# The upper half's q/k squares on GpSimd, and score 0 ahead of norms 3, in a DCT attention kernel

## The chip, the core and the metric

One core of a Trainium2 chip runs one launch of the kernel. The time is the device time of that launch in microseconds: 4558.13 us, the median of three runs (4554.15 to 4564.74). On the engines' names in the profile: PE is TensorE's matmul, PEld its weight load, ACT ScalarE, DVE VectorE, POOL GpSimd, SP SyncE, which here issues DMAs.

## The reference

The input x has shape (4, 256, 256, 64). It is group-normalised, turned by a two-dimensional DCT of 256x256, and then goes two ways: attention over channels inside each block of 8x8 coefficients, and two pointwise convolutions with gelu around a depthwise 3x3 one. The two results are blended with a coefficient map, turned back by the inverse DCT, and added to x. All is float32. The part that the change touches:

```python
q = _l2norm(split(x_tri @ Wq))
k = _l2norm(split(x_tri @ Wk))
v = split(x_tri @ Wv)
attn = jnp.einsum('bnhdm,bnhem->bnhde', q, k) * rescale[None, None]
attn = jax.nn.softmax(attn, axis=-1)
x0 = jnp.einsum('bnhde,bnhem->bnhdm', attn, v)
```

Each of q and k is divided by the root of the sum of its squares over the 64 positions of its block, per channel. There are 32 blocks to a strip of 8 rows.

## The kernel before

Three phases run one after another: forward (group norm and the DCT along the height), mix, and inverse (the inverse DCT along the height). The change lies in `mix_phase`.

**Periods.** The mix phase handles one strip of 8 rows of one of four images in a period: 16 strips x 4 images = 64 periods (`LAST`), plus three to drain. `periods` writes four periods out ahead, then loops over four at a time (`Fori`, index u), then writes out the last. Each engine has its own program with its own fixed order; only semaphores tie them. `live(n, lag)` says whether period n does the work of a strip that entered `lag` periods ago: dct, first convolution, q/k, scores and values belong to lag 0, the taps of the depthwise convolution to lag 1, the blend to lag 2, the turn back and the store to lag 3.

**The ring.** Three PSUM banks are handed round in the order of the list `RING`. TensorE fills one (`ring_tile` waits until the tile three places before was emptied), ScalarE empties it and counts `ring_emptied`. In that list q/k tiles stand as qk 0, qk 1, c2 2, qk 2, qk 3, c2 3, qk 4 to qk 7. So group j of the q/k matmuls (`q_and_k(n, j)`, tiles 2j and 2j+1, both banks asked for ahead of the first matmul) starts when: for j = 1, qk 1 is emptied; for j = 2, qk 3; for j = 3, qk 4 (and c2 3).

**q, k and norms.** xd holds the strip's spectrum, 64 channels on each half of the partitions. A q/k group makes 4 pairs of blocks for each half: matmuls of 64x128 (L843), the lower half h = 0 into one bank, the upper half h = 1 into the other. ScalarE reads each bank twice (L598 to L600): a copy to qk and a square to sq. TensorE then sums the squares over positions with `norms(n, j)` (L864; 32 matmuls, shown as 64 records), after `emptied(n, "qk", 2 * j + 1)`. `score(n, part)` multiplies q by k from qk, part 0 for pairs 0 to 7, part 1 for the rest (L877).

**Behind it.** ScalarE's next operation after the last q/k square is `conv_gelu(n, 0)` (L607), which frees the accumulator in PSUM for VectorE's taps (L704, then eight of L700). VectorE's order is: nine taps of the first half, four taps of the second, `bound_norm` (L709), tap, `invert_norm` (L714), tap, `pack_scores` (L720), three taps, `shift_logits` (L726 to L734), `make_probs` (to L748). Of these the first nine taps run ahead of the q/k stretch, since they wait for `conv_gelu(n-1, 1)` alone. ScalarE's root, `turn`, `left_scores`, `inverse` and the exponential come between. TensorE's `project` (L939) waits for the probabilities; then comes the next period's dct (L824), c1 (L832), and q/k. Two c2 matmuls of older strips (L853) stand between the q/k groups j = 0 and 1, and 1 and 2.

**GpSimd** runs `add_x(n, 0)` (L516), `add_p(n, 1, 2)` (L524), `spread_rk` (L528), `add_p(n, 0, 1)`, `add_x(n, 1)` and the eight steps of `blend` (L536, L539), in this order.

**SyncE** loads the next spectrum rows y after the dct, stores z, and at u == 2 loads coef (512 KB in each of two DMAs).

In the prediction q/k groups are numbered 1 to 4 for j = 0 to 3; norms, squares and c2 keep the code's numbers.

Of the kernel before, what the change touches and what calls it, by code (L numbers as in the profile page):

```python
# [45 lines left out]
TAPS = 9  # L46
LAST = STRIPS * B


# [229 lines left out]
def mix_phase(nc, y_dram, z_dram, w, psum):  # L279
    with ExitStack() as ctx:  # L280
# [3 lines left out]
        def sem(name):  # L284
            return ctx.enter_context(nc.semaphore("m_" + name))
# [51 lines left out]
        p_done = sem("p_done")  # L337
        u_done = sem("u_done")
        norm_full = sem("norm_full")
        norm_used = sem("norm_used")  # L340
# [25 lines left out]
        def at(n, per, c):  # L366
            if isinstance(n, int):
                return per * n + c
            s, u = n
            assert per * 4 + c > 0  # L370
            return s * (4 * per) + (per * u + c)

# [12 lines left out]
        def tiles_before(n, pos):  # L385

            if isinstance(n, int):
                return sum(0 <= m - lag < LAST for m in range(n + 1) for q, lag in enumerate(RING_LAG)
                           if m < n or q < pos)
            s, u = n  # L390
            return s * (4 * len(RING)) + (tiles_before(40 + u, pos) - 40 * len(RING))

# [4 lines left out]
        def bank_freed(n, *tile):  # L397
# [8 lines left out]
            value = tiles_before(spot // RING_LEN, spot % RING_LEN) + 1  # L406
            return value if isinstance(n, int) else n[0] * (4 * len(RING)) + (value - 40 * len(RING))

# [14 lines left out]
        def periods(eng, body):  # L423

            for n in range(4):
                body(n)
            with eng.Fori(1, LAST // 4) as s:
                for u in range(4):
                    body((s, u))
# [3 lines left out]
        with nc.Block() as block:  # L433
            @block.sync
            def _(sp):
# [18 lines left out]
                def strip_of(n, ahead):  # L454
# [3 lines left out]
                    s, u = n  # L458
                    return s + (u + ahead) // B, (u + ahead) % B

# [26 lines left out]
                def period(n):  # L487
                    u = n % 4 if isinstance(n, int) else n[1]
                    if u == 2 and live(n, 2):
# [7 lines left out]
                load_y(0, 0)  # L497
                for n in range(4):
                    period(n)
                with sp.Fori(1, LAST // 4 - 1) as s:  # L500
                    for u in range(4):
                        period((s, u))
                for n in range(LAST - 4, LAST + 3):
                    period(n)
# [3 lines left out]
            def _(pool):  # L508
# [10 lines left out]
                def add_p(n, i, lag):  # L519
# [4 lines left out]
                    nc.gpsimd.tensor_tensor(part, part, xc[:, rows], ALU.add).then_inc(u_done, 1)  # L524

                def spread_rk(n):
                    wait(pool, rnorm_ready, n, 1, 1)
# [13 lines left out]

                def period(n):
                    if live(n, 1):
                        add_x(n, 0)
# [7 lines left out]
                    if live(n, 2):  # L552
                        if isinstance(n, int):
                            pool.wait_ge(coef_loaded, (n - 2) // B * 32 + 32)
                        else:
                            pool.wait_ge(coef_loaded, n[0] * 32 + (n[1] - 2) // B * 32 + 32)
                        for q in range(4):
# [6 lines left out]
            def _(act):  # L564
# [29 lines left out]
                def q_and_k(n, j):  # L594
                    for h in range(2):
                        bank = ring_bank("qk", 2 * j + h).rearrange("p (t c) -> p t c", t=4)
                        act.wait_ge(ring_full, tile_done(n, "qk", 2 * j + h))
                        nc.scalar.activation(qk[:, 4 * j:4 * j + 4, h, :], bank, ACT.Identity)  # L598
                        nc.scalar.activation(sq[:, 4 * j:4 * j + 4, h, :], bank, ACT.Square  # L599
                                             ).then_inc(ring_emptied, 1)  # L600

# [196 lines left out]
            def _(pe):  # L798
# [57 lines left out]
                def norms(n, j):  # L856

                    if j == 0:
                        wait(pe, low_used, n, 4, -8)
                    emptied(n, "qk", 2 * j + 1)  # L860
                    for t in range(4 * j, 4 * j + 4):
# [82 lines left out]
                def period(n):  # L944
# [11 lines left out]
                    if live(n, 0):  # L956
                        q_and_k(n, 2)
                        norms(n, 1)
                        q_and_k(n, 3)
                        norms(n, 2)  # L960
                        norms(n, 3)
                        score(n, 0)
                    if live(n, 3):
# [196 lines left out]
```

## Time and profile before

| | |
|---|---|
| median of three runs | 4558.13 us |
| profiled execution, whole | 4561.5 us |
| its span, first to last instruction | 4559.8 us |
| TensorE busy | 3830.7 us |
| VectorE busy | 2700.7 us |
| ScalarE busy | 2507.5 us |
| GpSimd busy | 1330.9 us |
| mean granted clock of TensorE | 0.894 |

The forward phase ends at about 630 us, the inverse phase begins at about 4046 us; the mix phase lies between. The granted clock is a share of 2.4 GHz; 0.50 is 1.2 GHz. Views used are: the page, the waits (who waited for whom), the timeline (instructions in order of time, merged), and windows (busy time of each engine in a stretch).

### The profile page before, as it was taken

The page shows a single profiled execution, that of the slowest core. Times are in us where ns is not written, and L with a number is a line of the kernel's source. Part 1 is how long each engine was busy: PE and PEld are TensorE (multiplying, and loading weights), DVE is VectorE, ACT ScalarE, POOL GpSimd, SP SyncE. Part 2 cuts the span into 40 slices and gives each one's busy share as a digit, 9 for nine tenths or more (in the row PEclk, how much of TensorE's full clock was granted, in tenths as well). Part 3 has the DMA queues.
Part 4 walks back from the last instruction along what each step waited for, and adds up shares of the span by engine and source line. Part 5 has one row for each costly group of instructions (what it writes and reads, how often), then busy time and mean ns, then how long its engine had stood idle before and what let it go on. Part 6 is the DMA issues. An engine that isn't in the chain of part 4 may idle for free. (4 is left out here: it accounts for less than half of the span.)

```text
span 4559.8 us, 160482 instructions
## 1 busy us (share of the span) xinstructions
PE 3830.7 (84%) x69392; PEld 2444.1 (54%) x69392; DVE 2700.7 (59%) x3200; ACT 2507.5 (55%) x3977; POOL 1330.9 (29%) x869
## 2 busy tenths in 40 slices
PE   4779757888888888888888888888888888869998
PEld 2334335666566656665656656666656566533333
DVE  5665425666655666555666655666656666636666
ACT  2445435666566666566666656566666666622322
POOL 0000002434433434333434333333434343420000
PEclk9899878888898889898888888888898988889999
DMA  6576322222222222232222222222222222169999
GB/s 244 225 274 261 127 84 46 44 60 48 54 56 54 54 46 62 44 65 44 53 49 58 45 61 58 45 61 46 57 52 54 49 59 45 42 223 404 404 404 361
DMA packets 738225, 515.15 MB, mean 113 GB/s; under 512 B 610464, under 2 KB 612640, under 8 KB 727328
## 3 DMA queue, kind: packets, MB, share of 16 engines
q1 hardware_dynamic: 694048, 370.88, 29.6%
q10 hardware_dynamic: 34816, 67.12, 3.8%
q0 software_dynamic: 8704, 67.11, 3.6%
q8 instruction: 568, 9.31, 0.9%
q14 instruction: 89, 0.73, 0.0%
HBM read 303.19 MB, written 201.85 MB: 111 GB/s over the span
## 5 line engine op out<-in xcount | busy, mean ns | idle before, releaser
L700 DVE SCALAR_TENSOR_TENSOR psum<-m_h,m_tap_w,psum 128x1024 f32<-128x1024 f32 x1024 | 1314.6, 1284 | 29.4
L704 DVE TENSOR_SCALAR psum<-m_h,m_tap_w 128x1024 f32<-128x1024 f32 x128 | 164.1, 1282 | 1158.1 <-ACT m_xc L607 1158.1
L516 POOL TENSOR_TENSOR m_xc<-m_xc,m_xd 128x1024 f32<-128x1024 f32 x128 | 301.9, 2358 | 1124.6 <-ACT m_xc L607 1124.5
L524 POOL TENSOR_TENSOR m_hi<-m_hi,m_xc 128x1024 f32<-128x1024 f32 x128 | 303.4, 2370 | 756.8 <-ACT m_hi L570 756.8
L1042 PE MATMUL psum<-i_z_sb,i_idct_h 128*128 128x512 f32 x1024 | 457.2, 600 | 57.2 <-DMA i_z_sb<-z_dram 57.2
L274 PE MATMUL psum<-f_xn,f_dct_h 128*128 128x512 f32 x1024 | 448.4, 601 | 12.8 <-ACT f_xn L234 12.8
L843 PE MATMUL psum<-m_wqk,m_xd 64*128 64x128 f32 x4096 | 315.8, 297 | 125.9 <-ACT m_sq L599 125.9
L843 PEld LDWEIGHTS psum<-m_wqk,m_xd 64*128 64x128 f32 x4096 | 265.3, 198 | 285.0 <-ACT m_sq L599 236.2
L824 PE MATMUL psum<-m_dct_w,m_y_st 128*128 128x128 f32 x2560 | 333.8, 295 | 96.1 <-issue 61.7
L598 ACT ACTIVATE m_qk<-psum 128x512 f32<-128x512 f32 x512 | 307.3, 600 | 188.5 <-PE psum L843 188.5
L824 PEld LDWEIGHTS psum<-m_dct_w,m_y_st 128*128 128x128 f32 x2560 | 321.7, 209 | 103.6 <-issue 99.1
L939 PEld LDWEIGHTS psum<-m_wp,m_probs 32*32 32x32 f32 x16384 | 245.1, 106 | 226.1 <-issue 225.9
L1042 PEld LDWEIGHTS psum<-i_z_sb,i_idct_h 128*128 128x128 f32 x1024 | 190.6, 191 | 323.8 <-issue 321.6
L1077 ACT ACTIVATE i_x_sb<-i_x_sb,offset,gain 128x1024 f32<-128x1024 f32 x128 | 151.8, 1233 | 361.5 <-DMA i_x_sb<-x 361.5
L274 PEld LDWEIGHTS psum<-f_xn,f_dct_h 128*128 128x128 f32 x1024 | 197.3, 193 | 260.9 <-issue 260.9
L539 POOL TENSOR_TENSOR m_z<-m_z,m_hi 128x512 f32<-128x512 f32 x256 | 325.4, 1271 | 20.1
L536 POOL TENSOR_TENSOR m_z<-m_z,m_coef 128x512 f32<-128x512 f32 x256 | 325.6, 1272 | 7.7 <-DVE m_z L760 7.7
L864 PE MATMUL psum<-m_block_ones,m_sq 128*32 128x2 f32 x16384 | 208.0, 179 | 121.1 <-ACT m_sq L599 91.0
L939 PE MATMUL psum<-m_wp,m_probs 32*32 32x64 f32 x16384 | 287.2, 217 | 26.6 <-DVE m_probs L748 23.9
L599 ACT ACTIVATE m_sq<-psum 128x512 f32<-128x512 f32 x512 | 309.1, 604 | 0.0
L893 PE MATMUL psum<-m_ident,m_z 128*128 128x128 f32 x1024 | 241.0, 415 | 77.5 <-ACT m_zt L570 58.9
L926 PE MATMUL psum<-m_xd,m_wts 128*128 128x512 f32 x512 | 290.9, 650 | 0.0
(86 smaller groups left out, 5863.0 us busy)
## 6 DMA issues: line engine op xcount, KB each, us to landing
m_y_st<-y_dram SPq DMA_DIRECT2D x256, 320.0 KB, 5.4
f_x_sb<-x POOLq DMA_DIRECT2D x32, 2048.0 KB, 15.4
y_dram<-f_y_sb SPq DMA_DIRECT2D x64, 1024.0 KB, 7.0
z_dram<-m_out SPq DMA_DIRECT2D x256, 256.0 KB, 3.9
i_z_sb<-z_dram SPq DMA_DIRECT2D x256, 256.0 KB, 8.8
i_x_sb<-x SPq DMA_DIRECT2D x128, 512.0 KB, 12.0
result<-i_o_sb ACTq DMA_DIRECT2D x128, 512.0 KB, 7.4
m_coef<-coef SPq DMA_DIRECT2D x32, 512.0 KB, 6.4
```

The lines of the kernel that those rows point to most:

```text
L274: last = nc.tensor.matmul(psum[:, bank, :], dct_h[:, k, m * P:(m + 1) * P], xn[:, t % 2, g, k, :], start=(k == 0), stop=(k == 1))
L516: nc.gpsimd.tensor_tensor(part, part, rows_view(xd[par(n, 1)], 4 * i, 4), ALU.add).then_inc(p_done, 1)
L524: nc.gpsimd.tensor_tensor(part, part, xc[:, rows], ALU.add).then_inc(u_done, 1)
L536: nc.gpsimd.tensor_tensor(z[:, :, part], z[:, :, part], coef[:, :, part], ALU.mult).then_inc(z_step, 1)
L539: nc.gpsimd.tensor_tensor(z[:, :, part], z[:, :, part], hi[par(n, 2)][:, :, part], ALU.add).then_inc(z_step, 1)
L598: nc.scalar.activation(qk[:, 4 * j:4 * j + 4, h, :], bank, ACT.Identity)
L599: nc.scalar.activation(sq[:, 4 * j:4 * j + 4, h, :], bank, ACT.Square).then_inc(ring_emptied, 1)
L700: nc.vector.scalar_tensor_tensor(out=conv_acc, in0=rows, scalar=tap_w[:, t:t + 1], in1=conv_acc, op0=ALU.mult, op1=ALU.add).then_inc(tap_s ...
L824: last = nc.tensor.matmul(bank[:, m * W + q:(m + 1) * W:2], y_st[:, q, row].rearrange("p g c -> p (g c)"), dct_w[:, q, :], start=True, sto ...
L843: last = nc.tensor.matmul(banks[h][:, t * P:(t + 1) * P], xd[par(n, 0)][r, 2 * pair:2 * pair + 2].rearrange("p w k -> p (w k)"), qk_w[r, : ...
L939: last = nc.tensor.matmul(bank[r, m * C:(m + 1) * C], probs[r, 8 * j + m].rearrange("p s e -> p (s e)"), wp[r, :], start=True, stop=True)
L1042: last = nc.tensor.matmul(psum[:, 2 * (n % 4) + q, :], idct_h[:, k, m * P:(m + 1) * P], z_sb[:, slot, k, q, :], start=(k == 0), stop=(k == 1))
```

## The change

ScalarE's square of the upper half's banks goes away; it keeps their copy, which now releases the bank, and both operations for the lower half. GpSimd gets four new multiplications a period, each reading 128x512 of the copy twice and writing the upper half of sq; they stand first in its period. A new semaphore `squared` counts them, and each norms group waits for its own count besides the lower bank. In TensorE's order the first half of the scores now stands ahead of norms 3. The constant `UNROLL` stands for the 4 that was written out (in the other places too, `at`, `tiles_before`, `tile_done`, `strip_of`, the coef counts, with the same values).

```diff
@@ mix_phase: names
+UNROLL = 4
...
         u_done = sem("u_done")
+        squared = sem("squared")
...
-            for n in range(4):
+            for n in range(UNROLL):
                 body(n)
-            with eng.Fori(1, LAST // 4) as s:
-                for u in range(4):
+            with eng.Fori(1, LAST // UNROLL) as s:
+                for u in range(UNROLL):
                     body((s, u))
@@ GpSimd
+                def square(n, j):
+
+                    part = qk[:, 4 * j:4 * j + 4, 1, :]
+                    pool.wait_ge(ring_emptied, tile_done(n, "qk", 2 * j + 1))
+                    nc.gpsimd.tensor_tensor(sq[:, 4 * j:4 * j + 4, 1, :], part, part, ALU.mult).then_inc(squared, 1)
...
                 def period(n):
+                    if live(n, 0):
+                        for j in range(4):
+                            square(n, j)
                     if live(n, 1):
                         add_x(n, 0)
@@ ScalarE, q_and_k
-                        nc.scalar.activation(qk[:, 4 * j:4 * j + 4, h, :], bank, ACT.Identity)
-                        nc.scalar.activation(sq[:, 4 * j:4 * j + 4, h, :], bank, ACT.Square
-                                             ).then_inc(ring_emptied, 1)
+                        copied = nc.scalar.activation(qk[:, 4 * j:4 * j + 4, h, :], bank, ACT.Identity)
+                        if h:
+                            copied.then_inc(ring_emptied, 1)
+                        else:
+                            nc.scalar.activation(sq[:, 4 * j:4 * j + 4, h, :], bank, ACT.Square
+                                                 ).then_inc(ring_emptied, 1)
@@ TensorE, norms
-                    emptied(n, "qk", 2 * j + 1)
+                    emptied(n, "qk", 2 * j)
+                    wait(pe, squared, n, 4, j + 1)
@@ TensorE, period
                         norms(n, 2)
+                        score(n, 0)
                         norms(n, 3)
-                        score(n, 0)
```

## Rows read from the trace of the kernel before

**Rows 1.** The page, part 1: an engine's busy us (share of the span) xinstructions

```profile
PE 3830.7 (84%) x69392; PEld 2444.1 (54%) x69392; DVE 2700.7 (59%) x3200; ACT 2507.5 (55%) x3977; POOL 1330.9 (29%) x869
```

**Rows 2.** The page, part 5: groups; busy us, mean ns | idle before, releaser

```profile
L599 ACT ACTIVATE m_sq<-psum 128x512 f32<-128x512 f32 x512 | 309.1, 604 | 0.0
```

**Rows 3.** Waits, 700 to 3900 us: waiter <- releaser: us in total, times, longest

```profile
DVE psum L704 <- ACT m_xc L607: 1141.1, 63, 24.4
...
PEld psum L843 <- ACT m_sq L599: 224.3, 168, 2.0
...
POOL m_diag_rk L528 <- DVE m_rnorm L714: 148.5, 61, 4.7
```

**Rows 4.** Timeline of one q/k stretch: start us, us, engine, operation [idle before <-releaser]

```profile
2044.76 1.16 PE L843 MATMUL psum<-m_wqk,m_xd 64*128 64x128 f32 x16
...
2045.95 0.60 ACT L598 ACTIVATE m_qk<-psum 128x512 f32<-128x512 f32 x1 [0.49 <-PE psum L843]
2046.44 0.59 ACT L599 ACTIVATE m_sq<-psum 128x512 f32<-128x512 f32 x1
...
2047.40 0.62 ACT L599 ACTIVATE m_sq<-psum 128x512 f32<-128x512 f32 x1
...
2048.07 1.16 PE L843 MATMUL psum<-m_wqk,m_xd 64*128 64x128 f32 x16 [1.09 <-ACT m_sq L599]
...
2049.16 0.71 PE L864 MATMUL psum<-m_block_ones,m_sq 128*32 128x2 f32 x64
...
2051.38 1.16 PE L843 MATMUL psum<-m_wqk,m_xd 64*128 64x128 f32 x16 [0.45 <-ACT m_sq L599]
...
2053.70 1.16 PE L843 MATMUL psum<-m_wqk,m_xd 64*128 64x128 f32 x16 [0.53 <-ACT m_sq L599]
...
2056.82 1.06 ACT L607 ACTIVATE m_xc<-psum 128x1024 f32<-128x1024 f32 x1
...
2057.91 1.29 DVE L704 TENSOR_SCALAR psum<-m_h,m_tap_w 128x1024 f32<-128x1024 f32 x1 [15.85 <-ACT m_xc L607]
```

**Rows 5.** Timelines of GpSimd around that stretch, and of period 1 up to TensorE

```profile
2041.90 1.27 POOL L539 TENSOR_TENSOR m_z<-m_z,m_hi 128x512 f32<-128x512 f32 x1
...
2057.95 2.36 POOL L516 TENSOR_TENSOR m_xc<-m_xc,m_xd 128x1024 f32<-128x1024 f32 x1 [14.79 <-ACT m_xc L607]
...
711.41 1.05 POOL L528 TENSOR_TENSOR m_diag_rk<-m_rnorm,m_eye 128x512 f32<-128x512 f32 x1 [4.72 <-DVE m_rnorm L714]
...
712.52 1.22 PE L885 MATMUL psum<-m_diag_rk,m_ones 128*128 128x512 f32 x1 [3.53 <-POOL m_diag_rk L528]
```

**Rows 6.** Windows, gelu L607 to end of L748, three periods: length, engines' busy us, PEclk, DMA

```profile
2007.16:2028.29 21.13, 19.12 (x480) 13.62 (x480) 18.39 (x22) 12.24 (x19) 5.88 (x4) 0.80 0.21 53
2056.82:2079.23 22.41, 20.40 (x479) 14.51 (x480) 18.50 (x22) 12.24 (x19) 5.89 (x4) 0.70 0.20 49
2115.89:2136.57 20.68, 18.36 (x480) 13.27 (x480) 18.40 (x22) 12.13 (x19) 5.89 (x4) 0.86 0.22 54
```

**Rows 7.** Timeline behind the gelu of 2007.16

```profile
2013.42 0.22 DVE L709 TENSOR_SCALAR m_norm<-psum 128x64 f32<-128x64 f32 x1
...
2021.21 1.88 PE L853 MATMUL psum<-m_xc,m_wts 128*128 128x512 f32 x4
```

**Rows 8.** Windows: q/k stretches without and with hitch; dct up to c1, twice

```profile
2044.76:2056.82 12.06, 8.68 (x261) 6.35 (x260) 0.00 (x0) 9.70 (x19) 0.00 (x0) 1.00 0.34 57
1992.12:2007.16 15.04, 10.15 (x261) 7.72 (x260) 0.00 (x0) 9.70 (x19) 0.00 (x0) 0.83 0.84 154
2035.80:2040.37 4.57, 4.57 (x48) 4.57 (x41) 4.46 (x4) 2.99 (x5) 4.41 (x4) 1.00 0.01 2
2092.35:2099.43 7.08, 7.08 (x40) 7.08 (x41) 0.65 (x1) 2.39 (x4) 1.62 (x2) 0.62 0.01 2
```

**Rows 9.** Timelines: TensorE's pauses inside norms 1 and ahead of a dct

```profile
2002.69 0.50 PE L864 MATMUL psum<-m_block_ones,m_sq 128*32 128x2 f32 x23 [2.35 <-issue]
...
2092.35 2.92 PE L824 MATMUL psum<-m_dct_w,m_y_st 128*128 128x128 f32 x12 [4.73 <-issue]
```

More of the change, by code:

```diff
@@ L369, in at @@
             s, u = n
-            assert per * 4 + c > 0
-            return s * (4 * per) + (per * u + c)
+            assert per * UNROLL + c > 0
+            return s * (UNROLL * per) + (per * u + c)
         def wait(eng, sem_, n, per, c):
@@ L390, in tiles_before @@
             s, u = n
-            return s * (4 * len(RING)) + (tiles_before(40 + u, pos) - 40 * len(RING))
+            return s * (UNROLL * len(RING)) + (tiles_before(40 + u, pos) - 40 * len(RING))
         def tile_done(n, *tile):
@@ L406, in bank_freed @@
             value = tiles_before(spot // RING_LEN, spot % RING_LEN) + 1
-            return value if isinstance(n, int) else n[0] * (4 * len(RING)) + (value - 40 * len(RING))
+            return value if isinstance(n, int) else n[0] * (UNROLL * len(RING)) + (value - 40 * len(RING))
         def ring_bank(*tile):
@@ L458, in strip_of @@
                     s, u = n
-                    return s + (u + ahead) // B, (u + ahead) % B
+                    return s * (UNROLL // B) + (u + ahead) // B, (u + ahead) % B
                 def load_y(n, ahead):
@@ L487, in period @@
                 def period(n):
-                    u = n % 4 if isinstance(n, int) else n[1]
+                    u = (n if isinstance(n, int) else n[1]) % B
                     if u == 2 and live(n, 2):
@@ L497, in _ @@
                 load_y(0, 0)
-                for n in range(4):
+                for n in range(UNROLL):
                     period(n)
-                with sp.Fori(1, LAST // 4 - 1) as s:
-                    for u in range(4):
+                with sp.Fori(1, LAST // UNROLL - 1) as s:
+                    for u in range(UNROLL):
                         period((s, u))
-                for n in range(LAST - 4, LAST + 3):
+                for n in range(LAST - UNROLL, LAST + 3):
                     period(n)
@@ L555, in period @@
                         else:
-                            pool.wait_ge(coef_loaded, n[0] * 32 + (n[1] - 2) // B * 32 + 32)
+                            pool.wait_ge(coef_loaded, n[0] * (UNROLL // B * 32) + ((n[1] - 2) // B * 32 + 32))
                         for q in range(4):
```

## The prediction

> **What bounds the kernel now.** I read the page's busy shares first: TensorE, the busiest, stands at 84% [rows 1], so shares alone decide nothing. Among the costliest groups are ScalarE's squares L599, 512 of 0.60 us [rows 2]. The waits of the mix phase (700 to 3900 us; it runs 64 periods) say where it hurts [rows 3]. VectorE's largest, 1141 us ahead of its tap L704, ends with ScalarE's gelu L607, and TensorE's weight loads for the q/k matmuls wait 224 us for L599.
>
> The timeline puts these in one chain. One period, gelu to gelu, is 2056.82 - 2007.16 = 49.66 us [rows 4, 6]. After the gelu comes VectorE's stretch, up to the probabilities L748: three of them took 21.13, 22.41 and 20.68 us [rows 6]. TensorE then projects and does dct and c1. From its first q/k matmul at 2044.76 to the next gelu pass 12.06 us, in which VectorE is 0.00 busy, TensorE 8.68 and ScalarE 9.70 [rows 8]. VectorE has then been idle for 15.85 us, until the gelu [rows 4]. What this stretch gains, the period gains, as long as the others keep their length.
>
> **Within the stretch**, ScalarE and TensorE take turns. Copies and squares last 0.60 but start 0.48 to 0.49 apart (2045.95, 2046.44, and 2047.40 two steps on). The upper square of group 1 ends at 2047.40 + 0.62 = 2048.02, and TensorE's q/k group 2 starts at 2048.07; groups 3 and 4 start at 2051.38 and 2053.70, each ending a wait for L599 [rows 4]. Below, time counts from 2044.76.
>
> **The change, part by part.** ScalarE loses four squares a period, a step of 0.48 us each. An upper bank is now free after its copy. With the rows' own steps [rows 4]:
> - Group 1: copy at 1.19, lower square 1.68, upper copy 2.16 to 2.76. Group 2 starts at 2.81, not 3.31: 0.5 gained.
> - Group 2: its matmuls take TensorE to 3.90 (a step of 1.09, from 2048.07 to 2049.16), ScalarE starts at 4.00, and its upper copy ends at 5.57. TensorE meanwhile does norms 0 and c2 3. Norms 0 steps 0.64 or so (its record lasts 0.71); two c2 matmuls together last 1.88 and one matmul of this size about 1.02, so one c2 steps 0.86 [rows 7]. Without a wait for norms 0, TensorE is free at 3.90 + 0.64 + 0.86 = 5.40 and the bank at 5.62. Group 3 starts at 5.62 to 5.75, not 6.62: 0.9 to 1.0 gained so far.
> - Group 3: its lower square, which stays on ScalarE, frees group 4's bank. Group 4 starts 2.32 later, as before: 7.94 to 8.07, not 8.94.
> - Group 4: behind it copy, square, copy and then the gelu, one step fewer: 0.48 gained.
> Sum: 1.35 to 1.45 us in an ordinary period, 12.06 becoming about 10.7.
>
> **What GpSimd adds** is four multiplications of 128x512. The trace has none with one operand twice; the nearest are 1.27 us (a blend, 128x512, strided), 1.05 (L528, 128x512, broadcast operands) and half of a 128x1024 addition, 2.36 / 2 = 1.18 [rows 5]. I take 1.2, between the ends 1.05 and 1.27. The hand-over costs 0.07 us from ScalarE (the gelu ends at 2057.88, L516 starts at 2057.95) and 0.06 to TensorE (711.41 + 1.05 = 712.46, the matmul starts at 712.52) [rows 4, 5]. Square 0 ends at 2.83 + 1.2 = 4.03 and norms 0 starts at 4.1, so TensorE is free for group 3 at 4.1 + 0.64 + 0.86 = 5.60 (with 1.27: 5.67) where the bank allows 5.62. Square 1 ends at 5.64 + 1.2 = 6.84, norms 1 runs from 6.9 to 7.6, ahead of the bank at 7.94. Square 2 holds norms 2 until about 9.8, for which nobody on the path waits. I take 0.05 off: **1.35 us**.
>
> Is GpSimd free? Its last blend starts at 2041.90 and lasts 1.27, its first square is ready at 2047.6: 4.4 us of cover [rows 5]. Behind the squares in its queue stand add_x, add_p and spread_rk. Square 3 runs from about 10.8 to 12.0 while add_x could start at 11.75: 0.3 us late. spread_rk (L528) already waits 148.5 / 61 = 2.4 us for VectorE's reciprocal [rows 3], so the delay ends there; the c2 matmuls that read add_x's result start at 2021.21, 14 us behind the gelu [rows 7]. SyncE's queue isn't touched. TensorE gets one more wait instruction ahead of each norms group, with the matmuls behind it; I price them at nothing beyond the waits just counted.
>
> **The move of score 0** ahead of norms 3 fills TensorE's wait for square 3. With it norms 3 ends at about 13.0, or 2.4 us behind the gelu's start, and bound_norm reads it 2013.42 - 2007.16 = 6.26 behind that start [rows 6, 7]. Without it the pair would end with score 0 at 14.3, 1.3 us later and still 2.6 us ahead of bound_norm at 10.65 + 6.26 = 16.9; behind that hang ScalarE's root and all that empties the transposes' banks. Value: 0.
>
> **Periods with a hitch.** In one period of four (load_coef runs at u == 2, so in 16 of 64) the stretch is longer: 15.04 us, with a DMA share of 0.84 against 0.34 [rows 8]. Norms 1 stops in its middle for 2.35 us with no releaser [rows 9]. I read this as TensorE's instructions arriving late behind the coef and y loads. If they arrive at a fixed time, being there 0.9 us sooner gives nothing and only the last 0.48 stays. Between the ends 16 x 0.48 and 16 x 1.35 I take the lower, since those loads don't move.
>
> **Sum:** 48 x 1.35 + 16 x 0.48 = 65 + 8 = 73 us. The profiled execution took 4561.5 us (span 4559.8), 3.4 above the median 4558.1. It becomes 4488.5, and the median 4485. This case's own range: from 48 x 1.2 + 8 = 66 saved to 64 x 1.45 = 93, so 4465 to 4492.
>
> **A rule that speaks against it.** GpSimd's addition of 128x1024 took 2.36 us [rows 5]. The Trainium skill (GPSIMD Engine Reference, Section 3.1) gives some 2.6 cycles an element at 1.2 GHz for two operands, by estimate 1.11 us for 512 elements besides dispatch, and calls VectorE the engine for such work. The trace agrees with the size; but both engines are idle in this stretch, so the advice changes no term.
>
> **Rivals.**
> A. *The clock in VectorE's stretch.* At a granted clock of 0.80, 0.70 and 0.86 it lasted 21.13, 22.41 and 20.68 us [rows 6]; scores and k norms come later from a slow TensorE. Fewer pauses among the q/k groups could leave all at 20.7, against a mean of 21.4: 64 x 0.7 = 45 us less, 4440. Or the new pause before norms 2 makes all 22.4: 64 x 1.0 = 64 more, 4549. For the first: TensorE's idle time in the q/k stretch falls from 12.06 - 8.68 = 3.4 us to about 2.0. Against both: its wait behind the root stays.
> B. *Square 3 and VectorE's first tap exclude each other.* They overlap by some 0.35 us. If the tap had to wait, 64 x 0.35 = 22 us: 4507. Against: L704 and L516 start 0.04 us apart and keep 1.29 and 2.36 us [rows 4, 5]. The Trainium skill (SBUF — State Buffer, Section "SBUF: two separate sides") has such a lock between GpSimd and VectorE operations with two SBUF inputs; a tap reads only one.
> C. *Only ScalarE's last step is saved.* If a square with its hand-overs takes 2.1 us or more, norms 0 holds c2 3 and group 3 at their old places, and the change does only part of what it says: 64 x 0.48 = 31 us, 4527. The 2.36 us of L516 would be that price; half its size speaks against it.
> D. *Slower.* Behind a pause of 4.73 us TensorE's dct up to c1 took 7.08 us at a clock of 0.62, not 4.57 at 1.00 [rows 8, 9]. If the new order of pauses put half speed (1.2 of 2.4 GHz) on the dct of every period, that costs 64 x 2.51 = 161 us and gives 4646; it decides from 73 / 2.51 = 29 periods of 64. Against: scores, idct, low and project lie between the norms and the dct.
>
> **How the numbers follow.** Forecast 0.56; A's better side 0.12, its worse side 0.08; B 0.10; C 0.10; D 0.04. About 0.2% (9 us) can be told from no change. Faster holds all but D and half of A's worse side, 0.92; same 0.04; slower 0.04. The range from 4438 to 4530 takes in A's better side, B and C, and leaves out A's worse side, D and some tails.
>
> **What would show it.** Right: first q/k matmul to gelu 10.7 us in ordinary periods and 14.6 where it was 15.04; squares on GpSimd of 1.1 to 1.3 us; ScalarE busy 256 x 0.60 = 154 us less; VectorE's stretch still 21.4 in the mean. Wrong: norms 0 or 1 waiting for GpSimd long enough to hold groups 3 or 4; the hitch moved or grown; half speed in other parts of the period.

## The result: 1.8% faster, and the profile after

The changed kernel took 4476.5 us in the median of four runs (4470.1 to 4479.8) against 4557.4 before (four runs), a ratio of 0.9819 with a 95% interval from 0.9802 to 0.9836. The prediction was 4485 us in a range from 4438 to 4530. The profiled execution took 4475.4 us with a span of 4473.7.

The page, part 1 and rows of part 5, for the changed kernel ([rows 1, 2] answer to them). GpSimd has 256 new squares; ScalarE is 2507.5 - 2390.3 = 117 us less busy.

```profile
PE 3807.9 (85%) x69392; PEld 2431.9 (54%) x69392; DVE 2698.9 (60%) x3200; ACT 2390.3 (53%) x3721; POOL 1594.0 (36%) x1125
...
L718 DVE TENSOR_SCALAR psum<-m_h,m_tap_w 128x1024 f32<-128x1024 f32 x128 | 164.1, 1282 | 1078.3 <-ACT m_xc L621 1078.3
...
L532 POOL TENSOR_TENSOR m_sq<-m_qk 128x512 f32<-128x512 f32 x256 | 266.5, 1041 | 834.8 <-ACT m_qk L609 834.8
```

The waits of the mix phase, 700 to 3900 us, changed kernel (us in total, times, longest), beside [rows 3]. The q/k matmuls of groups 2 and 3 wait for the copy L609 where they waited for the square; the norms' matmuls wait 23 us in all for GpSimd; spread_rk keeps its 2.4 us.

```profile
DVE psum L718 <- ACT m_xc L621: 1078.3, 65, 22.8
...
POOL m_diag_rk L536 <- DVE m_rnorm L728: 150.0, 63, 4.6
...
PEld psum L857 <- ACT m_qk L609: 136.0, 124, 1.5
...
DVE m_logits L734 <- ACT m_left_s L634: 81.4, 62, 2.5
...
PE psum L879 <- POOL m_sq L532: 23.0, 54, 0.7
```

The timeline of one q/k stretch of the changed kernel, as [rows 4] is of before:

```profile
2067.65 1.16 PE L857 MATMUL psum<-m_wqk,m_xd 64*128 64x128 f32 x16
...
2068.84 0.60 ACT L609 ACTIVATE m_qk<-psum 128x512 f32<-128x512 f32 x1 [0.48 <-PE psum L857]
2069.34 0.59 ACT L613 ACTIVATE m_sq<-psum 128x512 f32<-128x512 f32 x1
2069.82 0.60 ACT L609 ACTIVATE m_qk<-psum 128x512 f32<-128x512 f32 x1
...
2070.47 1.16 PE L857 MATMUL psum<-m_wqk,m_xd 64*128 64x128 f32 x16 [0.60 <-ACT m_qk L609]
2070.50 1.04 POOL L532 TENSOR_TENSOR m_sq<-m_qk 128x512 f32<-128x512 f32 x1 [11.75 <-ACT m_qk L609]
2071.59 0.71 PE L879 MATMUL psum<-m_block_ones,m_sq 128*32 128x2 f32 x64
...
2073.29 1.16 PE L857 MATMUL psum<-m_wqk,m_xd 64*128 64x128 f32 x16
...
2075.62 1.16 PE L857 MATMUL psum<-m_wqk,m_xd 64*128 64x128 f32 x16 [0.50 <-ACT m_sq L613]
...
2078.26 1.04 ACT L621 ACTIVATE m_xc<-psum 128x1024 f32<-128x1024 f32 x1
...
2078.47 1.04 POOL L532 TENSOR_TENSOR m_sq<-m_qk 128x512 f32<-128x512 f32 x1 [1.29 <-ACT m_qk L609]
...
2079.34 1.29 DVE L718 TENSOR_SCALAR psum<-m_h,m_tap_w 128x1024 f32<-128x1024 f32 x1 [21.64 <-ACT m_xc L621]
```

Counted from the first line, groups 2, 3 and 4 start at 2.82, 5.64 and 7.97 us and the gelu at 10.61. Before it was 3.31, 6.62, 8.94 and 12.06. Norms 0 starts at 3.94, right behind group 2. The last GpSimd square (2078.47 to 2079.51) lies over the first 0.17 us of the first tap, which keeps its 1.29 us; so it is in all sixty periods of the table.

Two windows of the changed kernel, an ordinary stretch and one with the hitch, beside [rows 8] (length, busy us of PE, PEld, DVE, ACT, POOL, clock, DMA share, GB/s):

```profile
2067.65:2078.26 10.61, 8.71 (x258) 6.32 (x257) 0.00 (x0) 7.86 (x15) 3.12 (x3) 1.00 0.39 65
2164.76:2179.23 14.47, 10.63 (x287) 8.13 (x294) 0.00 (x0) 7.87 (x16) 3.12 (x3) 0.84 0.86 160
```

The ordinary stretch is 1.45 us shorter, the one with the hitch is not. The table has the same reading for every kernel: the sixty periods from the fourth on, read off the timelines; the q/k stretch from the first q/k matmul to the gelu, VectorE's stretch from the gelu's start to the end of L748 (L762 here). Each ratio is to runs of the kernel before on the same chip.

| kernel | q/k stretch, median | q/k stretch, each fourth period, mean | VectorE's stretch, mean | ratio to before |
|---|---|---|---|---|
| before | 12.07 | 14.43 | 21.39 | 1 |
| changed | 10.65 | 14.50 | 21.23 | 0.9819 |
| e1, squares alone | 10.64 | 14.70 | 21.28 | 0.9819 |
| e2, move alone | 12.07 | 13.96 | 21.70 | 1.0018 |
| e3, small coef, before | 12.07 | 12.13 | 21.25 | 0.9913 |
| e4, small coef, changed | 10.61 | 10.61 | 21.35 | 0.9703 |
| e5, last square only | 11.59 | 13.42 | 21.54 | 0.9953 |
| e6, double squares | 12.47 | 14.28 | 21.56 | 1.0087 |
| e7, groups 2, 3 whole | 9.68 | 14.14 | 21.74 | 0.9791 |
| e9, y before coef | 10.64 | 14.26 | 21.32 | 0.9839 |
| e11, both scores ahead | 10.64 | 14.37 | 23.60 | 1.0127 |
| e12, three engines | 9.29 | 14.25 | 22.08 | 0.9728 |
| e13, both of these | 9.29 | 12.01 | 24.80 | 1.0061 |
| e14, VectorE instead | 10.62 | 14.54 | 21.40 | 0.9822 |

In e7 "groups 2, 3" are j = 2 and 3, the last two.

### The profile page after: what moved, and what is told of

It reads as the page before. It is cut to its first block and busy times, and to the rows that moved or that the text cites. A ratio compares the mean times of both kernels' runs of the same rounds, so it can differ in the third digit from the quotient of the medians.

```text
span 4473.7 us, 160872 instructions
## 1 busy us (share of the span) xinstructions
PE 3807.9 (85%) x69392; PEld 2431.9 (54%) x69392; DVE 2698.9 (60%) x3200; ACT 2390.3 (53%) x3721; POOL 1594.0 (36%) x1125
## 3 DMA queue, kind: packets, MB, share of 16 engines
q8 instruction: 564, 9.24, 0.9%
## 5 line engine op out<-in xcount | busy, mean ns | idle before, releaser
L532 POOL TENSOR_TENSOR m_sq<-m_qk 128x512 f32<-128x512 f32 x256 | 266.5, 1041 | 834.8 <-ACT m_qk L609 834.8
L609 ACT ACTIVATE m_qk<-psum 128x512 f32<-128x512 f32 x512 | 307.4, 600 | 225.0 <-PE psum L857 225.0
```

Source lines behind the costliest of these rows:

```text
L609: copied = nc.scalar.activation(qk[:, 4 * j:4 * j + 4, h, :], bank, ACT.Identity)
```

## Experiments: the two parts apart

**e1, the squares alone.**

```diff
-                        score(n, 0)
                         norms(n, 3)
+                        score(n, 0)
```

> The changed kernel with score 0 back behind norms 3; the squares stay on GpSimd. Theory 1 (the gain is ScalarE's four steps in the q/k stretch, the move is worth nothing): 4474 to 4482 us against 4476 of the changed kernel, stretch from first q/k matmul to gelu 10.6 us in ordinary periods, bound_norm still 6.25 us behind the gelu. Theory 2 (the move matters, because norms 3 otherwise keeps TensorE waiting for square 3 and puts score 0 and the transposes 1.3 us later): the pack_scores wait or bound_norm grows, 0.3 us a period or more, 4495 us and up.

Measured: 4482.3 us, ratio 0.9819 (0.9796 to 0.9843) to before on the same chip, the very ratio of the whole change. The q/k stretch is 10.64 us and bound_norm still comes 6.25 us behind the gelu. Theory 1 holds; the gain is the squares'. Between the gelu and the last score matmul the move only exchanges one idle time of TensorE for another. In e1 it waits there for other engines 1.72 us a period and stands without a releaser 0.77 us; in the changed kernel it is 0.27 and 2.09 us. The last score matmul ends 9.8 us behind the gelu in both. The score matmuls' pauses without a releaser in e1, against 85.8 us in 53 in the changed kernel (shown with e11):

```profile
PE psum L892 <- issue: 38.7, 39, 1.9
```

What these pauses are is read below, with the hitch.

**e2, the move alone**, made in the kernel before: the same line moved the other way.

> The kernel before with only score 0 ahead of norms 3; all squares on ScalarE. Theory 1: TensorE fills 1.5 us of waiting for ScalarE's last square with score 0, which nobody on the path wants early, so 4552 to 4562 us, no change from 4557; q/k stretch 12.07 us. Theory 2: some of the 81 us that the change brought come from here, 4540 or less. Theory 3 (clock: one pause less among the norms keeps TensorE at full speed longer): VectorE's stretch falls from 21.39 us in the mean to 21.2 or less, about 10 us, 4547.

Measured: 4576.8 against 4567.4 us on this chip, ratio 1.0018 (1.0003 to 1.0033). No gain from the move, so theory 2 falls, and so does theory 3: VectorE's stretch is 21.70 us, 0.31 longer than before. There, shift_logits' wait for k norms is 27.3 us in 39 periods where it was 14.8 in 19, with a clock in the stretch of 0.79 as before; that is 12.5 of the 20 us by which VectorE's stretches grew. The hitch stretches are shorter, 13.96 us, with group 4 at half speed in two of the fifteen and not in eight. If anything the move alone costs some 8 us; together with the squares no cost of it can be told (0.9819 with it and without).

**e5, only the last square.**

```diff
-                        for j in range(4):
-                            square(n, j)
+                        square(n, 3)
...
-                        if h:
+                        if h and j == 3:
                             copied.then_inc(ring_emptied, 1)
...
-                    emptied(n, "qk", 2 * j)
-                    wait(pe, squared, n, 4, j + 1)
+                    emptied(n, "qk", 2 * j + (j < 3))
+                    if j == 3:
+                        wait(pe, squared, n, 1, 1)
```

> The changed kernel, but only the upper square of the last q/k group (j = 3) is on GpSimd; the others are back on ScalarE and release their bank. Theory 1 (each of three squares on the path is one step of 0.48 us): ordinary stretches 12.07 - 0.48 = 11.59 us, 23 to 31 us less than before, ratio 0.993 to 0.995. The remaining 0.97 us of an ordinary period then belongs to the squares of groups j = 0 and 1, which let TensorE start its next group sooner. Rival (all of the gain is the gelu behind the last square): 10.6 us, ratio 0.982.

Measured: ratio 0.9953 (0.9940 to 0.9965), 21 us, and a median stretch of 11.59 us, exactly one step of 0.48 less. The other 0.97 us of an ordinary period come from groups 1 and 2 releasing their banks sooner. The gain in time is just under the 23 to 31 us that were expected; VectorE's stretch read 21.54, 0.15 us longer than before, for a reason that no row shows.

## Experiments: how long GpSimd may take, and who else could square

**e6, each square done twice.**

```diff
+                    nc.gpsimd.tensor_tensor(sq[:, 4 * j:4 * j + 4, 1, :], part, part, ALU.mult).then_inc(half_squared, 1)
+                    wait(pool, half_squared, n, 4, j + 1)
                     nc.gpsimd.tensor_tensor(sq[:, 4 * j:4 * j + 4, 1, :], part, part, ALU.mult).then_inc(squared, 1)
```

> The changed kernel with each of GpSimd's squares done twice in a row (2.1 us with the wait between instead of 1.04). Worked through from the first q/k matmul: norms 0 starts at 5.0 instead of 3.94, c2 3 at 5.65, group 3 at 6.5 instead of 5.64, group 4 at 8.85 instead of 7.97. Theory 1 (the hand-over lies 0.3 us under the point where it would hold TensorE, and above that costs one for one): ordinary stretches 11.5 us, 42 us more than the changed kernel, ratio 0.991. Rival (GpSimd's length doesn't matter in this stretch, TensorE has other slack): 10.65 us, ratio 0.982. Rival (GpSimd's queue then delays add_x and what is behind it): VectorE's stretch grows too.

Measured: ratio 1.0087 (1.0065 to 1.0110), slower than before, where 0.991 was expected. The timeline of one period of e6 on TensorE:

```profile
1951.96 1.16 PE L860 MATMUL psum<-m_wqk,m_xd 64*128 64x128 f32 x16
...
1957.01 0.71 PE L882 MATMUL psum<-m_block_ones,m_sq 128*32 128x2 f32 x64 [1.07 <-POOL m_sq L535]
...
1958.71 1.16 PE L860 MATMUL psum<-m_wqk,m_xd 64*128 64x128 f32 x16
...
1961.04 1.16 PE L860 MATMUL psum<-m_wqk,m_xd 64*128 64x128 f32 x16 [0.50 <-ACT m_sq L616]
...
1963.77 1.03 PE L882 MATMUL psum<-m_block_ones,m_sq 128*32 128x2 f32 x64 [1.56 <-POOL m_sq L535]
```

Norms 0 waits 1.07 us for GpSimd, and group 3 starts at 6.75, 0.25 later than worked out. This period's stretch is 11.72 us, close to the 11.5 expected. Of the 45 ordinary periods thirty read so. But nine read 13.2 to 13.3 us, with a granted clock of 0.84 to 0.87 from the first q/k matmul to the gelu, and six 14.7 us, with 0.68: there TensorE, after these longer pauses, goes down to half speed inside the q/k stretch. (So the table's median, 12.47, lies between two groups.) One of each kind, as windows:

```profile
1210.17:1223.46 13.29, 9.62 (x197) 6.55 (x196) 0.00 (x0) 7.85 (x15) 6.19 (x6) 0.87 0.30 52
1319.58:1334.23 14.65, 12.12 (x260) 8.87 (x260) 0.00 (x0) 7.86 (x16) 6.23 (x6) 0.68 0.32 60
```

In the changed kernel none of the 45 does. So past its hidden length a longer square costs time once as a wait, 1.1 us a period, and in a third of the periods a second time by the clock. The hitch periods hardly change (14.28).

**e7, both halves of the last two groups on GpSimd.** ScalarE only copies for j = 2 and 3; GpSimd squares 128x1024 at once.

```diff
+WHOLE = (2, 3)
...
+                    if j in WHOLE:
+                        whole = qk[:, 4 * j:4 * j + 4].rearrange("p t h c -> p (t h c)")
+                        pool.wait_ge(ring_emptied, tile_done(n, "qk", 2 * j + 1))
+                        nc.gpsimd.tensor_tensor(sq[:, 4 * j:4 * j + 4].rearrange("p t h c -> p (t h c)"),
+                                                whole, whole, ALU.mult).then_inc(squared, 1)
+                        return
...
-                        if h:
+                        if h or j in WHOLE:
```

> The changed kernel with both halves' squares of the last two q/k groups (j = 2, 3) on GpSimd as one multiplication of 128x1024 each (about 2.1 us). Theory 1: the lower square of j = 2 no longer holds the bank of j = 3 (0.4 us), and one more step falls away ahead of the gelu (0.48): ordinary stretches 9.75 us, 0.9 less; norms 3 then ends some 3.3 us behind the gelu, still inside the 6.25 to bound_norm. 43 to 51 us less than the changed kernel, ratio 0.971. Rival (norms late: bound_norm more than 6.3 us behind the gelu, VectorE's stretch longer): ratio 0.982 or more. Rival (GpSimd late for spread_rk, so that k norms and shift_logits wait): VectorE's stretch over 21.4.

Measured: ratio 0.9791 (0.9772 to 0.9810). The q/k stretch did what was worked out, 9.68 us against 9.75, but VectorE's stretch grew by 0.5 us to 21.74. Of 48 x 0.97 + 16 x 0.36 = 52 us only 0.0028 x 4560 = 13 came through, give or take 12 by the two intervals; the two profiled spans differ by 11.6 us. It isn't bound_norm, which stays 6.27 us behind the gelu; the waits of e7 in the mix phase show pack_scores:

```profile
DVE m_logits L741 <- ACT m_left_s L641: 111.7, 62, 2.8
...
POOL m_diag_rk L543 <- DVE m_rnorm L735: 98.7, 63, 3.8
```

pack_scores waits 111.7 us where it waited 81.4 in the changed kernel (1.8 against 1.3 a period). Norms 3, then the transposes of `turn`, then score 1 and left_s come later relative to the gelu: the last score matmul ends 10.25 us behind it, not 9.76, which is the 0.5 us. GpSimd's 98.7 us of waiting for the reciprocal show that spread_rk is still not the late one.

**e14, VectorE in GpSimd's place** for the upper squares; GpSimd's square goes away (not shown below), and VectorE runs its own between the first nine taps and the next.

```diff
+                def square_high(n, j):
+                    part = qk[:, 4 * j:4 * j + 4, 1, :]
+                    dve.wait_ge(ring_emptied, tile_done(n, "qk", 2 * j + 1))
+                    nc.vector.tensor_tensor(sq[:, 4 * j:4 * j + 4, 1, :], part, part, ALU.mult).then_inc(squared, 1)
```

> The change with VectorE in GpSimd's place: the upper squares on VectorE, lower ones on ScalarE, GpSimd without squares. Theory 1 (the stretch is set by ScalarE's steps and the banks; a square of 1.04 us on GpSimd is already hidden): ordinary stretches 10.6 us, ratio 0.981 to 0.984, no better than GpSimd, though a square takes about 0.7 us. Rival (GpSimd's hand-over still costs some tenths): stretches 10.3 or less, ratio 0.977. Rival (square 3 delays VectorE's first tap): VectorE's stretch longer by 0.2 us.

Measured: ratio 0.9822 (0.9799 to 0.9845), stretch 10.62 us. A square of 0.69 us instead of 1.04 brings nothing: ScalarE and the banks set the stretch. Nor does square 3 delay the first tap, which starts 1.08 us behind the gelu here and in the changed kernel. VectorE's stretch reads 21.40 us here and 21.23 there, with no cause that the rows show.

**e12, three engines.** GpSimd squares the lower halves, VectorE the upper ones, ScalarE only copies. Of the edit, ScalarE's and TensorE's parts; VectorE's function is that of e14.

```diff
-                        copied = nc.scalar.activation(qk[:, 4 * j:4 * j + 4, h, :], bank, ACT.Identity)
-                        if h:
-                            copied.then_inc(ring_emptied, 1)
-                        else:
-                            nc.scalar.activation(sq[:, 4 * j:4 * j + 4, h, :], bank, ACT.Square
-                                                 ).then_inc(ring_emptied, 1)
+                        nc.scalar.activation(qk[:, 4 * j:4 * j + 4, h, :], bank, ACT.Identity).then_inc(ring_emptied, 1)
...
-                    emptied(n, "qk", 2 * j)
                     wait(pe, squared, n, 4, j + 1)
+                    wait(pe, squared_high, n, 4, j + 1)
```

> All squares off ScalarE: GpSimd squares the lower halves, VectorE (idle in this stretch) the upper ones, ScalarE only copies; order of scores as changed. Worked through: group 2 at 2.33, group 3 at 4.9, group 4 at 6.75, gelu at 8.9. Theory 1 (the stretch follows ScalarE's steps until TensorE's own work bounds it): ordinary stretches 8.9 us, 1.7 less than the changed kernel; the hitch periods gain little because their instructions arrive at a fixed time; ratio 0.965 to 0.970. Rival (as with groups 2 and 3 whole on GpSimd, where the norms and with them the turn and pack_scores fell behind the gelu and VectorE's stretch grew by 0.5 us): stretches 8.9, but VectorE's 21.7 or more, ratio 0.972 to 0.976.

Measured: 4438.5 us, ratio 0.9728 (0.9705 to 0.9752), the fastest of all that do the whole computation, 41 us below the change by the ratios and 30 by the two profiled spans. The stretch is 9.29 us instead of 8.9, and VectorE's stretch 22.08: the rival was right, and by the same wait as in e7:

```profile
DVE m_logits L736 <- ACT m_left_s L630: 127.9, 63, 3.7
```

Here the last score matmul ends 10.7 us behind the gelu. Between the two TensorE waits for other engines 0.04 us a period, and stands without a releaser 2.66 us.

## Experiments: the hitch in every fourth period

**e3 and e4, small coef loads**, in the kernel before and in the changed one. They leave out seven of eight rows of each coef load after the first strip, so the blend's values are wrong at the same cost.

```diff
+                        rows = K if isinstance(n, int) and n < 4 else 1
-                        sp.dma_start(coef[half * C:(half + 1) * C],
-                                     w["coef"][bass.ds(s * K + half * P, K), :]...
+                        sp.dma_start(coef[half * C:(half + 1) * C, 0:rows],
+                                     w["coef"][bass.ds(s * K + half * P, rows), :]...
```

> The kernel before, but after the first strip each coef load brings one row of eight (64 KB instead of 512 KB in each of two DMAs); the other rows keep old values, so the blend uses wrong coefficients at the same cost. Theory 1 (the hitch in every fourth period is TensorE's instructions coming late behind the coef and y loads): the long q/k stretches (14.43 us in the mean) fall to 12.1, which is 16 x 2.35 = 38 us, 4519 us or a little less. Rival (the hitch belongs to TensorE's place in its program, whatever the loads do): unchanged, 4557.

> The changed kernel with the same small coef loads. In the changed kernel the long stretches read 14.50 us, no shorter than before, while ordinary ones fell by 1.45. Theory 1 (the hitch ends when the instructions arrive, at a fixed time, so it eats what was gained ahead of it): without it every stretch is 10.65, 16 x 3.85 = 62 us less than the changed kernel, 4415 us, and the change is then worth 64 x 1.45 = 93 us plus some 10 of VectorE's stretch, about 104 against e3. Rival: the change's squares delay these periods by themselves (GpSimd late there): the long stretches stay above 12 us.

Measured: ratio 0.9913 (0.9886 to 0.9940), 44 us in the medians where 38 were expected, and 0.9703 (0.9676 to 0.9730). The windows of the stretches that had the hitch, first e4, then e3:

```profile
2147.05:2157.66 10.61, 9.14 (x273) 6.63 (x273) 0.00 (x0) 7.86 (x16) 3.12 (x3) 1.00 0.72 136
```

```profile
2186.70:2198.77 12.07, 8.85 (x261) 6.46 (x260) 0.00 (x0) 9.71 (x20) 0.00 (x0) 0.99 0.63 120
```

Without the heavy loads the hitch is gone in both (three of e3's fifteen such periods keep a pause of 0.7 to 0.8 us), and the change is then worth 4523.2 - 4427.2 = 96 us, a ratio of 0.9703 / 0.9913 = 0.979, against 81 us with it and 104 expected. That the coef load causes the hitch is shown.

Where the hitch stands in the changed kernel:

```profile
2171.51 0.43 PE L879 MATMUL psum<-m_block_ones,m_sq 128*32 128x2 f32 x30
2175.04 0.69 PE L879 MATMUL psum<-m_block_ones,m_sq 128*32 128x2 f32 x34 [3.10 <-issue]
2175.66 2.08 PE L857 MATMUL psum<-m_wqk,m_xd 64*128 64x128 f32 x16
```

Over the fifteen such periods of each profile, it ends 10.44 us (10.37 to 10.66) behind the first q/k matmul before and 10.53 (10.24 to 10.83) after, though TensorE came to it at 7.19 us and not at 8.22 (9.32 in three of them). So its end hardly moves. The last line shows a second loss: group 4 takes 2.08 us where 1.16 is normal, at half speed. That befell twelve of the fifteen periods in the changed kernel (one more in part) and eight before (one more in part).

**What TensorE waits for there** can be read from the DMA packets. One queue, q8, carries packets of the kind `instruction`, of 16 KB each. The changed kernel has 564 of them, 9.24 MB. The only engine with enough instructions for that is TensorE, whose 69,392 matmuls and as many weight loads make 67 bytes each. The pause above lasts from 2171.94 to 2175.04. These are the queues from 2166 to 2172.3, then from 2172.3 to 2173.8 (packets, MB, share of the 16 DMA engines):

```profile
q1 hardware_dynamic: 2701, 1.31, 115.0%
```

```profile
q1 hardware_dynamic: 1264, 0.32, 126.9%
q8 instruction: 1, 0.02, 5.5%
```

The first window has no instruction packet; the second has the one of 2172.42 to 2173.73, and TensorE goes on 1.31 us after its end. So it is in each of the fifteen hitches of either kernel: such a packet starts 7.5 to 8.0 us behind the first q/k matmul, and TensorE resumes 1.3 to 1.7 us after its end. With the small coef loads the same packet starts at 5.3 to 6.2 us (e3) and 4.0 to 4.7 us (e4). The hitch is thus the wait for TensorE's instructions, which come late while coef is loaded, at the same time in both kernels. When a packet was asked for, no row shows, and so not how the load delays it.

Nor is the hitch the only one. From 700 to 3900 us in the changed kernel TensorE has 122 pauses of over 0.5 us without a releaser. All of them end 1.2 to 1.9 us behind the end of an instruction packet, though there is only one packet in 5.8 us. They stand mostly among norms and scores, whose matmuls are so short that 64 of them, with their loads, take 0.71 us.

**e9, y before coef.**

```diff
-                    if u == 2 and live(n, 2):
-                        load_coef(n)
                     if live(n, -1):
                         sp.wait_ge(ring_full, tile_done(n, "dct", 4))
                         load_y(n, 1)
+                    if u == 2 and live(n, 2):
+                        load_coef(n)
```

> The changed kernel; in every fourth period SyncE issues the y load first and the coef load behind it. Theory 1 (the hitch is TensorE's instructions queued behind coef and y together, inside norms 1): the coef transfers move some 6 us later, the hitch moves behind norms 1 or shrinks, the long stretches fall from 14.5 towards 10.65; up to 62 us less, ratio 0.968 to 0.980. Rival (the total of the two loads decides, whatever their order): long stretches stay at 14.5, ratio 0.982.

Measured: ratio 0.9839 (0.9815 to 0.9863), hitch stretches 14.26 us. The order hardly matters; the rival holds. The instruction packet starts at 7.1 to 8.5 us here.

## Experiments: the scores

**e11, both halves of the scores ahead of norms 3.**

```diff
                         score(n, 0)
+                        emptied(n, "qk", 7)
+                        settle()
+                        score(n, 1)
                         norms(n, 3)
                     if live(n, 3):
                         turn(n)
-                    if live(n, 0):
-                        score(n, 1)
-                    if live(n, 3):
                         inverse(n)
```

> The changed kernel with both halves of the scores ahead of norms 3 (TensorE first waits until the last upper bank is copied); the turn and the inverse then follow each other. Theory 1 (the move of score 0 was worth nothing because pack_scores hangs on score 1, behind the turn, not on score 0): VectorE's wait of pack_scores for ScalarE's left_s, 81 us in 62 periods (1.3 each), falls to 0.1 to 0.4, VectorE's stretch from 21.2 to about 20.1, 50 to 75 us less than the changed kernel, ratio 0.966 to 0.971. Rival (norms 3 now comes 1.4 us later and bound_norm, root and turn with it): bound_norm over 6.3 us behind the gelu, ratio 0.98 or more.

Measured: 4618.4 us, ratio 1.0127 (1.0103 to 1.0151). My theory missed altogether; the rival had the direction, not the size. The timeline of e11 on TensorE and VectorE behind a gelu at 2081.12:

```profile
2083.58 1.70 PE L892 MATMUL psum<-m_qk 64*32 64x32 f32 x127 [1.97 <-issue]
...
2087.58 0.75 PE L892 MATMUL psum<-m_qk 64*32 64x32 f32 x48 [2.29 <-issue]
2088.26 1.03 PE L879 MATMUL psum<-m_block_ones,m_sq 128*32 128x2 f32 x64
...
2089.36 0.23 DVE L723 TENSOR_SCALAR m_norm<-psum 128x64 f32<-128x64 f32 x1 [1.90 <-PE psum L879]
```

The score matmuls stop twice for about 2 us with no releaser, and norms 3 behind them ends when bound_norm has waited 1.90 us. Bound_norm comes 7.7 us behind the gelu in the mean, not 6.25, and VectorE's stretch is 23.6 us. These stops are waits for instructions too: packets of q8 end at 2082.18 and 2086.19, and TensorE goes on at 2083.58 and 2087.58. In the changed kernel the score matmuls have such stops too, but fewer; norms 3 ends 4.0 us behind the gelu, while VectorE still has taps to do. The waits view of the changed kernel, then of e11:

```profile
PE psum L892 <- issue: 85.8, 53, 2.4
```

```profile
PE psum L892 <- issue: 191.3, 115, 2.7
```

In e11 norms 3 ends 7.6 us behind the gelu, with 3.2 us a period of pauses for instructions ahead of it. Without these it would end at some 4.4 us, an estimate from these two readings, and bound_norm would not wait.

**e13, three engines with both scores ahead.**

> The two edits of the last two kernels together: squares on GpSimd and VectorE, both score halves ahead of norms 3. If they act on different stretches they add: ordinary q/k stretches 8.9 us and VectorE's stretch about 20.2, ratio 0.950 to 0.957, 4340 to 4370 us. If they share a limit (TensorE's norms and scores behind the gelu), less than either sum.

Measured: ratio 1.0061 (1.0040 to 1.0083). The stretches are short (9.29 us). With the hitch they are 12.0 us in the mean: in eight of the fifteen the instruction packet starts at 3.9 to 6.2 us and the stretch is 9.3 to 11.6 us long, in seven at 7.4 to 7.7 us with 13.4 to 14.2. So the hitch's end hangs on the packet. But bound_norm comes 9.5 us behind the gelu and VectorE's stretch reads 24.8. The two edits share the limit: in this order both score halves and norms 3 must be done 6.25 us after the gelu, and the sooner the gelu comes, the less room there is. Of the 9.4 us that they take, 3.9 are pauses for instructions.

## Why the prediction was right, and where not

- **The chain** (ScalarE's squares hold the banks, the gelu, and through it VectorE): right. Group starts were worked out as 2.81, 5.62 to 5.75, 7.94 to 8.07 and the gelu at about 10.7; they are 2.82, 5.64, 7.97, 10.61. e5 shows the last step, and e1 against e5 the other two.
- **A GpSimd square** was taken at 1.2 us between 1.05 and 1.27: it takes 1.04, just below the lower end, the size of L528. So the 0.05 us taken off an ordinary period for its hand-over was not needed, and of the range 1.35 to 1.45 the upper end came: 48 x 1.45 = 70 us instead of 65.
- **The hitch periods** were the step that failed in size. The prediction kept 0.48 us in each of 16. Its ground, instructions that arrive at a fixed time, was right. The last step was gained too (from the end of group 4 to the gelu 1.48 us, not 1.96), but the stretches read 14.50 against 14.43 us, no gain. Three things ate it: the hitch ends 0.09 us later; what is left of norms 1 behind it takes 0.58 us, not 0.35 (34 matmuls and not 23 in the periods shown); and group 4 takes 1.91 us, not 1.68, since it runs at half speed in twelve periods and not in eight. Why the clock fell more often is not shown; TensorE's pause ahead of it began 1 us sooner. 16 x (0.48 + 0.07) = 9 us less than predicted.
- **VectorE's stretch** was left at 21.4 and read 21.23, and the stretch to the next dct 8.71 against 8.82: 64 x 0.16 + 64 x 0.11 = 17 us that no term had. With them the sum is 70 - 1 + 17 = 86 us, the difference of the two spans, 4559.8 - 4473.7 = 86.1. The clock in VectorE's stretch rose from 0.785 to 0.816, which is the direction of rival A's better side. But e1 has 21.28, e4 21.35, e14 21.40 and e3 21.25, so readings of one execution scatter by as much, and the cause is open. Rival A's better side, 0.7 us in each period, did not come: 0.16 at most.
- **ScalarE's busy time** fell by 117 us, not by the 256 x 0.60 = 154 that the prediction named as a sign. Its records overlap, and a square adds only its step: 256 x 0.48 = 123.
- **The move** was priced at 0: e1 says so. The ground was that it fills TensorE's wait for square 3; it did, but TensorE's pauses for instructions, which the prediction had only in the hitch, took the room. e2 has the move at 8 us slower by itself, in part by VectorE's longer wait for k norms, which the prediction didn't have.
- **Rival B** (squares and taps exclude each other): no; the tap keeps 1.29 us (with an overlap of 0.17 us, not of 0.35). **Rival C**: no, GpSimd is hidden, and e6 shows that a square of about 2.1 us brings group 3 to 6.75 us, close to its old place, as C says; but with the clock it would have made a loss, more than C's price. **Rival D**: no; dct to c1 takes 5.02 against 5.05 us in the mean.

## What to carry to other kernels

An engine that reads each bank twice while others wait for it is best relieved of the second read of the bank that is waited for, by any engine that idles in that stretch; how fast that one is matters only until its work is hidden (0.69 and 1.04 us gave the same time). Then look at what comes next behind the point that moved: here 1.45 us came through whole in each ordinary period; of the next 0.97 us (e7) about a quarter did, of the next 1.36 us (e12) about half, since pack_scores then waited longer for score 1 and left_s. A wait that ends at a fixed time, like the hitch, swallows what is gained ahead of it. And where an engine stands without a releaser among many short instructions, look for its instruction packets before moving work to it: the orders of e11 and e13 looked free by the semaphores, and with the pauses for instructions both came out slower than the kernel before.

## What the hardware showed that was not expected

**VectorE and GpSimd take turns at operations with two inputs in SBUF.** In e14, where VectorE squares alone, a square takes 0.69 us; in e12, where GpSimd's square starts about 0.44 us ahead of it, 1.14, in all 256 cases (1.140 to 1.147), while GpSimd's stays at 1.04. The groups of e14 and of e12, and one pair in e12's timeline:

```profile
L722 DVE TENSOR_TENSOR m_sq<-m_qk 128x512 f32<-128x512 f32 x248 | 171.7, 692 | 870.5 <-ACT m_qk L606 870.5
```

```profile
L721 DVE TENSOR_TENSOR m_sq<-m_qk 128x512 f32<-128x512 f32 x248 | 283.5, 1143 | 711.4 <-ACT m_qk L610 711.4
```

```profile
2100.43 1.04 POOL L533 TENSOR_TENSOR m_sq<-m_qk 128x512 f32<-128x512 f32 x1 [3.48 <-ACT m_qk L610]
...
2100.87 1.14 DVE L721 TENSOR_TENSOR m_sq<-m_qk 128x512 f32<-128x512 f32 x1 [5.02 <-ACT m_qk L610]
```

GpSimd ends at 2101.47; VectorE ends 0.54 us later, at 2102.01, where it takes 0.69 alone, so some 0.15 us of it had passed before. Only this order, GpSimd first, was seen. The first tap, with one input in SBUF, is not touched by a GpSimd square over its first 0.17 us (1.29 us with and without). The Trainium skill (SBUF — State Buffer, Section "Who interferes with whom") has both: two SBUF inputs on VectorE contend with a GpSimd operation that reads SBUF, and whoever comes first holds the port; the traces agree with it in that the first keeps its 1.04 us and the second is late. It is part of why e12's stretch is 9.29 us and not 8.9: norms 0, which could start at 3.42 us by TensorE, starts at 3.60, behind VectorE's square; the c2 matmuls behind it step 1.05 us where 0.86 was reckoned, and group 3 starts at 5.29 and not 4.9.

**Short pauses of TensorE can cost twice.** In e6, with TensorE pausing 1.07 and 1.56 us for GpSimd ahead of the norms, 15 of the 45 ordinary q/k stretches ran partly at half speed (13.2 to 13.3 us at a granted clock of 0.84 to 0.87, and 14.7 us at 0.68, against 11.72 us in the others).

**TensorE can run out of instructions.** Its instructions come in packets of 16 KB, and every long pause of it without a releaser in the changed kernel ends 1.2 to 1.9 us behind the end of one. In e11 it ran 127 score matmuls and their weight loads, 1.70 us, between two such pauses of about 2 us; the two packets started 3.9 us apart.
